# Second layer of a two-layer vision block: value copies on two engines, finer spreads, projection ends in the values' banks

## What was changed

The copies of the values out of PSUM are split: ScalarE copies the even heads, VectorE the odd heads (`dve_values`, a new semaphore `v_odd`). A spread can be called one pass at a time, and ScalarE's order puts single passes between its value copies, and passes for the next image's pair 2 between the copies of units 4 and 5. The projection's results 6 to 8 go to bank 2 of `OB` and to the two banks of the values, so the next image's first unit finds other results in its banks. VectorE does all transpositions of a weight pair before the centrings. GpSimd scales pair 2 before it waits for unit 3. Residual loads take 2 DMA commands a pair instead of 3, stores 3 instead of 4, and the order of commands changes.

```diff
+        PB = OB[0:6] + [OB[2]] + VB + OB[3:6]
+        AFTER = [None] * 6 + [2, None, None, 3, 4, 5]
+        BANK_OF = [0, 1, 6, 9, 10, 11]
+        VB_USES = [7, 8]
...
-        def act_spread(act, i, g, hp, k):
+        def act_spread(act, i, g, hp, k, last=None):
...
-            for last in range(2):
+            for last in (range(2) if last is None else (last,)):
...
             for kb in range(V_BANKS):
                 if kb >= 2:
                     pe.wait_ge(v_ready, V_BANKS * (2 * i + g) + kb - 1)
+                    pe.wait_ge(v_odd, V_BANKS * (2 * i + g) + kb - 1)
                 elif g == 0:
-                    at(pe, v_ready, V_BANKS * 2 * i - 1 + kb)
+                    at(pe, res_done, LEAD + PROJ * (i - 2) + VB_USES[kb] + 1)
...
         def act_values(act, i, g, kb):
...
-            for par in range(2):
-                rows64 = slice(64 * par, 64 * par + 64)
-                copy = act.activation(vbd[rows64, n0:n1, :, HD * par:HD * (par + 1)],
-                                      VB[kb % 2][rows64, 0:(n1 - n0) * CH]
-                                      .rearrange("p (n h d) -> p n h d", h=NHP, d=HD), ACT.Copy)
-            copy.then_inc(v_ready, 1)
+            dst, src = values_of(g, kb, 0)
+            act.activation(dst, src, ACT.Copy).then_inc(v_ready, 1)
+
+        def dve_values(dve, i, g, kb):
+            dve.wait_ge(v_raw, V_BANKS * (2 * i + g) + kb + 1)
+            if kb == 0:
+                at(dve, o_raw, NU * UB * (i - 1) + NU // 2 * UB * (g + 1))
+            dst, src = values_of(g, kb, 1)
+            dve.tensor_copy(dst, src).then_inc(v_odd, 1)
...
         def pe_unit(pe, i, u):
...
                 if k < 6:
-                    pe.wait_ge(res_done, LEAD + PROJ * i - 5 + k)
+                    pe.wait_ge(res_done, LEAD + PROJ * (i - 1) + BANK_OF[k] + 1)
...
-        def pe_proj(pe, i):
+        def pe_proj(pe, i, front):
...
-                if j >= 6:
-                    pe.wait_ge(res_done, LEAD + PROJ * i + j - 5)
+                if AFTER[j] is not None:
+                    pe.wait_ge(res_done, LEAD + PROJ * i + AFTER[j] + 1)
+                if PB[j] in VB:
+                    kb = V_BANKS - 2 + VB.index(PB[j])
+                    last = i + 1 if front else i
+                    pe.wait_ge(v_ready, V_BANKS * (2 * last + 1) + kb + 1)
+                    pe.wait_ge(v_odd, V_BANKS * (2 * last + 1) + kb + 1)
...
# SyncE's image: order of DMA commands
                 load_for_residual(i, 2)
+                store(i, 1)
                 if norms:
                     load_for_norm(i + 2, 5)
-                store(i, 1)
+                load_for_residual(i, 3)
                 if norms:
                     load_for_norm(i + 2, 6)
-                load_for_residual(i, 3)
-                if norms:
                     load_for_norm(i + 2, 7)
...
# VectorE's image
+            def values_and_turn(i, g, i_turn, g_turn, hp):
+                for n, k in enumerate(ORDER):
+                    dve_values(dve, i, g, 2 * n)
+                    dve_turn(dve, i_turn, g_turn, hp, k)
+                    dve_values(dve, i, g, 2 * n + 1)
...
-                turn(i, 1, 0)
                 if front:
-                    for jp in range(2):
+                    values_and_turn(i + 1, 0, i, 1, 0)
+                else:
+                    turn(i, 1, 0)
+                turn(i, 1, 1)
+                if front:
+                    for jp in range(JP):
                         dve_centre(dve, i + 1, jp)
-                for n, k in enumerate(ORDER):
-                    dve_turn(dve, i, 1, 1, k)
-                    if front:
-                        dve_centre(dve, i + 1, 2 + n)
-                if front:
-                    for jp in range(5, JP):
-                        dve_centre(dve, i + 1, jp)
-                    dve_total(dve, i + 1, 0)
+                        if jp == 5:
+                            dve_total(dve, i + 1, 0)
+                    dve_reciprocal(dve, i + 1, 0)
+                    dve_total(dve, i + 1, 1)
+                    dve_reciprocal(dve, i + 1, 1)
                 add(i, 3)
-                if front:
-                    dve_total(dve, i + 1, 1)
-                    for n in range(2):
-                        dve_reciprocal(dve, i + 1, n)
                 add(i, 4)
                 add(i, 5)
...
-                for pr in range(4):
-                    if front and pr < NHP:
-                        turn(i + 1, 0, PAIRS_IN_TURN[pr])
-                    dve_residual(dve, i, pr)
...
+                values_and_turn(i + 1, 1, i + 1, 0, 2)
+                dve_turn(dve, i + 1, 0, 0, ODD)
+                dve_turn(dve, i + 1, 0, 0, EVEN_A)
+                dve_residual(dve, i, 0)
+                dve_turn(dve, i + 1, 0, 0, EVEN_B)
+                dve_turn(dve, i + 1, 0, 1, ODD)
+                dve_residual(dve, i, 1)
+                dve_turn(dve, i + 1, 0, 1, EVEN_A)
+                dve_turn(dve, i + 1, 0, 1, EVEN_B)
+                dve_residual(dve, i, 2)
+                dve_residual(dve, i, 3)
...
# ScalarE's image
+                passes = [(k, last) for k in ORDER for last in range(2)]
                 for b in range(UB):
                     act_copy(act, i, 2, b)
-                for n, k in enumerate(ORDER):
-                    if front:
-                        act_values(act, i + 1, 0, n)
-                    act_spread(act, i, 1, 1, k)
                 if front:
-                    for kb in range(KINDS, V_BANKS):
+                    for kb in range(V_BANKS):
                         act_values(act, i + 1, 0, kb)
+                        act_spread(act, i, 1, 1, *passes[kb])
                     act_exp(act, i + 1, 0)
                     act_exp(act, i + 1, 1)
-                for u in (3, 4, 5):
-                    for b in range(UB):
+                    copies = [(u, b) for u in (3, 4, 5) for b in range(UB)]
+                    for n, (u, b) in enumerate(copies):
                         act_copy(act, i, u, b)
-                if front:
-                    for n, k in enumerate(ORDER):
-                        act_values(act, i + 1, 1, 2 * n)
-                        act_spread(act, i + 1, 0, 2, k)
-                        act_values(act, i + 1, 1, 2 * n + 1)
-                    for hp in (0, 1):
-                        for k in ORDER:
-                            act_spread(act, i + 1, 0, hp, k)
+                        if 4 <= n < 8:
+                            act_spread(act, i + 1, 0, 2, *passes[n - 4])
+                    act_spread(act, i + 1, 0, 2, EVEN_B)
+                    for kb in range(V_BANKS):
+                        act_values(act, i + 1, 1, kb)
+                        act_spread(act, i + 1, 0, 0, *passes[kb])
+                    for k in ORDER:
+                        act_spread(act, i + 1, 0, 1, k)
                     for k in ORDER:
                         act_spread(act, i + 1, 1, 2, k)
...
```

More of the change, by code:

```diff
@@ L753, in outlook_layer @@
         t_ready = sem("t_ready")
-        v_raw, v_ready = sem("v1_raw"), sem("v1_ready")
+        v_raw, v_ready, v_odd = sem("v1_raw"), sem("v1_ready"), sem("v1_odd")
         o_raw, copied, folded = sem("o1_raw"), sem("copied"), sem("folded")
@@ L841, in pool_pool @@
                 at(pool, a_raw, JP * i)
-                past(pool, out_stored[1], 64 * 2 * (i - 1))
+                past(pool, out_stored[1], 48 * 2 * (i - 1))
             at(pool, pooled_ready, n)
@@ L860, in pe_logits @@
                     pe.wait_ge(v_ready, 2 * V_BANKS * i + V_BANKS - 1 + jp)
+                    pe.wait_ge(v_odd, 2 * V_BANKS * i + V_BANKS - 1 + jp)
                 else:
@@ L971, in pe_values, with values_of @@
                 mm.then_inc(v_raw, 1)
+        def values_of(g, kb, par):
+            n0 = V_TILES * g + VB_TILES * kb
+            n1 = min(n0 + VB_TILES, V_TILES * (g + 1))
+            rows64 = slice(64 * par, 64 * par + 64)
+            return (vbd[rows64, n0:n1, :, HD * par:HD * (par + 1)],
+                    VB[kb % 2][rows64, 0:(n1 - n0) * CH].rearrange("p (n h d) -> p n h d", h=NHP, d=HD))
         def act_values(act, i, g, kb):
@@ L976, in act_values @@
                 at(act, o_raw, NU * UB * (i - 1) + NU // 2 * UB * (g + 1))
-            n0 = V_TILES * g + VB_TILES * kb
-            n1 = min(n0 + VB_TILES, V_TILES * (g + 1))
-            for par in range(2):
-                rows64 = slice(64 * par, 64 * par + 64)
-                copy = act.activation(vbd[rows64, n0:n1, :, HD * par:HD * (par + 1)],
-                                      VB[kb % 2][rows64, 0:(n1 - n0) * CH]
-                                      .rearrange("p (n h d) -> p n h d", h=NHP, d=HD), ACT.Copy)
-            copy.then_inc(v_ready, 1)
+            dst, src = values_of(g, kb, 0)
[6 more added lines that the diff above has]
+            dve.tensor_copy(dst, src).then_inc(v_odd, 1)
         def pe_unit(pe, i, u):
             g = u // 3
```

(98 more changed lines are left out.)

## The computation

```python
def _L1_conv_ref(x, Wv, Wa, ba, Wp, bp):      # x is _gn(x); 6 heads of 32; K=3, stride 2, KK=9
    v = x @ Wv
    patches = ...                              # 3x3 patches of v, stride 2: (B, 28*28, 9, 6, 32)
    pooled = x.reshape(Bn, h, 2, w, 2, C).mean(axis=(2, 4))
    a = pooled.reshape(Bn, h * w, C) @ Wa + ba
    a = softmax(a.reshape(Bn, h * w, 6, 9, 9) * SCALE, axis=-1)
    out = jnp.einsum('bnhpq,bnqhd->bnphd', a, patches)
    acc = ...                                  # the nine outputs added back at their 3x3 places
    return acc[:, 1:57, 1:57, :] @ Wp + bp
# x = x + _L1_conv_ref(_gn(x), ...)
```

## The kernel as it stood

| | |
|---|---|
| median of 3 runs | 7319.52 us (7316.79 to 7329.01) |
| the profiled execution: time, span | 7325.19 us, 7323.4 us |
| busy over the span: TensorE, its weight loads | 90%, 69% |
| busy over the span: VectorE, ScalarE, GpSimd | 70%, 58%, 26% |
| second layer (4050 to 7310 us): TensorE, VectorE, ScalarE, GpSimd busy | 2668.69, 1915.54, 2026.92, 1375.75 us of 3260 us |
| granted TensorE clock there, share of full speed | 0.90 |

### Its profile

The page is one execution under the profiler, slowest core; times in us unless marked ns, Lnnn a source line. Parts: engine busy times, 40 slices in busy tenths (PEclk is TensorE's granted clock), DMA queues, the critical chain, the costliest instruction groups (busy, mean ns, idle before and its releaser), DMA issues. The chain is left out here.

```text
span 7323.4 us, 187238 instructions
## 1 busy us (share of the span) xinstructions
PE 6566.9 (90%) x67716; PEld 5018.4 (69%) x67716; DVE 5147.1 (70%) x7926; ACT 4245.3 (58%) x11171; POOL 1929.6 (26%) x2511
## 2 busy tenths in 40 slices
PE   7999999999999999999999668888888888888887
PEld 5777777777777777777677457666666766666666
DVE  6787878888787888878787546556655565656555
ACT  4555555555555555555555356666666666666665
POOL 1111111111111111111111244444444444444442
PEclk9999999999999999999999888999989999899999
DMA  1212111121211112121111123233333333333233
GB/s 33 53 26 53 26 39 39 26 53 26 53 26 42 37 26 53 26 53 26 46 33 26 44 48 73 70 77 81 81 71 81 81 81 81 81 72 73 71 78 84
DMA packets 569765, 393.12 MB, mean 54 GB/s; under 512 B 417747, under 2 KB 566132, under 8 KB 566325
## 3 DMA queue, kind: packets, MB, share of 16 engines
q1 hardware_dynamic: 569396, 387.26, 21.6%
HBM read 233.02 MB, written 154.14 MB: 53 GB/s over the span
## 5 line engine op out<-in xcount | busy, mean ns | idle before, releaser
L358 POOL TENSOR_TENSOR prob<-prob,rtotal 128x1176 f32<-128x1176 f32 x256 | 559.1, 2184 | 3570.8 <-DVE rtotal L353 3570.8
L927 ACT ACTIVATE z<-a 32x126 f32<-32x126 f32 (+1 forms) x4608 | 1218.2, 296 | 273.8 <-DVE t L948 173.4
L948 DVE STREAM_TRANSPOSE t<-z 128x1536 f32<-128x1536 f32 x576 | 1010.7, 1782 | 405.0 <-ACT z L927 403.9
L240 PE MATMUL l_bank<-xn,wqkv 96*128 96x392 f32 (+1 forms) x3072 | 1080.0, 498 | 45.5 <-ACT q L251 41.9
L967 PE MATMUL l_bank<-wv,xn 96*64 96x96 f32 x14336 | 765.7, 277 | 272.7 <-ACT vbd L981 245.1
L1004 PE MATMUL l_bank<-t,vbd 128*64 128x144 f32 (+2 forms) x12288 | 840.3, 300 | 184.9 <-DVE rb L1098 109.9
L1004 PEld LDWEIGHTS l_bank<-t,vbd 128*64 128x64 f32 x12288 | 783.9, 143 | 250.4 <-DVE rb L1098 119.2
L967 PEld LDWEIGHTS l_bank<-wv,xn 96*64 96x64 f32 x14336 | 738.2, 160 | 295.4 <-ACT vbd L981 266.6
L240 PEld LDWEIGHTS l_bank<-xn,wqkv 96*128 96x128 f32 (+1 forms) x3072 | 569.7, 189 | 533.1 <-ACT q L251 62.0
L274 PE MATMUL l_bank<-wqkv,xn 96*128 96x192 f32 (+1 forms) x4096 | 782.3, 332 | 0.0
L392 ACT ACTIVATE pt<-l_bank 128x384 f32<-128x384 f32 x1024 | 474.7, 489 | 526.5 <-PE l_bank L367 526.2
(11 more groups left out here) (104 smaller groups left out, 9633.2 us busy)
## 6 DMA issues: line engine op xcount, KB each, us to landing
x<-in_x SPq DMA_DIRECT2D x32, 2352.0 KB, 13.0
x_scratch<-x SPq DMA_DIRECT2D x32, 2352.0 KB, 11.8
pooled<-x_scratch SPq DMA_DIRECT2D x512, 147.0 KB, 3.0
rb<-x_scratch SPq DMA_DIRECT2D x128, 392.0 KB, 3.5
out<-rb SPq DMA_DIRECT2D x128, 294.0 KB, 3.0
out<-rb SPq DMA_DIRECT2D x384, 98.0 KB, 2.7
rb<-x_scratch SPq DMA_DIRECT2D x256, 98.0 KB, 3.5
wqkv<-in_w_qkv SPq DMA_DIRECT2D x1, 436.5 KB
```

The costliest lines, as they stand in the source:

```text
L240: mm = pe.matmul(QK[n % 2][:, 0:ROW], wqkv[0:rows, kc, n * 128:(n + 1) * 128], xn[0:rows, s, kc, :, 0:NTOK], start=(kc == 0), stop=(kc == ...
L358: pool.tensor_tensor(pr, pr, rtotal[:, :].unsqueeze(2).broadcast_to([128, PAIRS * HEADS, NTOK]), ALU.mult).then_inc(prob_ready, 1)
L927: act.activation(diagonal, src[:, qy, p0:p1, :, :], ACT.Copy).then_inc(signal, 1)
L948: dve.transpose(t[:, hp, REGION[k]:REGION[k] + NCOL * 32].rearrange("p (y x l b) -> p x y b l", y=K, l=32, b=2), z[:, k, :].rearrange("p ( ...
```

## Timing with the edit

New time over old: 1.0802, so slower.

The changed kernel takes 7909.51 us (median of 4 runs, 7900.86 to 7918.74) against 7321.42 us before: a ratio of 1.0802, with a 95% interval of 1.0784 to 1.0821. The loss is 588 us, 18.4 us for each of the 32 images of the second layer. The first layer is the same in both.

The account below looks back on a forecast made before the run. TensorE with the engines freeing its banks bounds an image (93.2 us, at most 13.8 to win); 4 + 1.5 - 3 - 1 = 1.5 us an image, times 31 about 46 us, so 7273 us, range 7140 to 7350 us.

Parts of the forecast that it names:

- the residuals' term: First unit's wait for residuals: its banks end earlier and the load comes earlier, 1.5 us an image won.
- The other side named in the prediction: ScalarE starts second-half values 3 us late, late transpositions eat the gain: 2 us an image lost, about 7380 us; slower 0.25.
- Logits: TensorE's logits: three centring waits of about 1 us become one of some 4 us, 1 us an image lost.
- Values, second half: Second half's value copies: the first stands behind pair 2's spreads, which wait for scaled weights, 3 us an image lost.
- Values, first half: First half's value copies: VectorE does one beside ScalarE's, though spreads between often wait for a transposition, 4 us an image won.

## Review

### Why the prediction was wrong

The forecast was 7273 us, 0.6% faster; the kernel took 7909.51 us, 8% slower and far outside the range.

**The main cause was not in the sum: merged DMA commands that land late.** Each residual pair is now loaded by two commands and stored by three, and the merged one describes its memory side as a view of 2 x 64 rows, so that its outermost, slowest dimension is 2. With these commands split again, and everything else as changed, the kernel took 7532.2 us; merging them alone in the kernel before made 7326.72 us, as measured beside it, into 7703.71 us. So this part costs 377 us of the 588, either way. Splitting the commands but giving each a view of 2 x 32 rows took 7926.98 us, so the loss lies neither in the number of commands nor in the bytes of one, but in the slowest dimension of 2. In the chain of work that ended last, in one image, a store landed after 7.21 and 10.98 us where it took 2.48 and 3.42 us before. The Trainium skill states the rule: its page "DMA: Bandwidth & Descriptors", in "Rules for kernel authors", says that an outermost dimension of size c below 16 confines the whole DMA to at most c of the 16 engines. The runs agree: 7532.2 us with 64 rows outermost and 7926.98 us with 2, and the profile's packet counts fit 16 small packets for a half command with 64 rows outermost and 2 for one with 2 outermost. In the last 2.68 us of the landing of 10.98 us the 16 DMA engines were busy 0.14 of the time, as much as 2.2 engines. Which engines carried which command, no run here shows.

**The step that failed for it** is the residuals' term: "with an earlier load I estimate 1.5 us won", and that saved DMA commands count only there. Projection and units 0 to 2 together went from 35.07 to 48.80 us an image, 13.7 us lost. The prediction rightly saw that the last residuals wait for store, then load. But it put nothing into the sum for longer landings, though the commands in that very chain had got a new shape.

**The other side named in the prediction** was 7380 us: ScalarE starts the second half's values late, behind the spreads of pair 2, and late transpositions eat the rest. With the commands split the kernel took 7532.2 us, 2.8% over the kernel before, so that side had the sign right for what is left, but not the size. So without the DMA commands the forecast of faster would have been wrong too. Of the 206 us left, the one cause shown is the order of centrings, 97 us, which the forecast had counted under the logits.

**Logits: right mechanism, mis-sized.** "One wait of some 4 us instead: 1 us lost": the wait was 4.01 us, but the stage lost 3.8 us with split commands (16.42 to 20.22) and 2.6 us in the whole change. The waits for centring alone rose about as forecast, from 2.9 to 4.0 us an image (30.9 and 35.2 us in 1000 us), but they are not all. Waits of 5.6 us in 1000 us for value copies came between the first of them, 0.6 us an image. And TensorE's matmuls behind the wait run slower: the logits' matmuls were busy 468.9 us in the whole run, 436.4 us before, 1.0 us an image. The three come to 2.7 us. TensorE's clock was granted 1.00 in the 1.85 us before the wait and 0.50, the lower level of 1.2 GHz, in the first 3.37 us after it. With the centrings mixed in between the transpositions again and the DMA commands split the kernel took 7435.31 us instead of 7532.2, so there this order alone costs 97 us.

**Values, second half: right direction, too small, and its price is conditional.** "I estimate 3 us lost there": 4.1 us were lost (13.81 to 17.87). On ScalarE in the changed kernel the first spread of pair 2 waits for the scaled weights, and the spreads follow between the copies of the units, with the first value copy (vbd) behind them all:

```profile
5161.24 1.94 ACT L932 ACTIVATE z<-a 32x126 f32<-32x126 f32 x6 [3.64 <-POOL a L917]
5163.20 0.39 ACT L1039 ACTIVATE y<-l_bank 128x256 f32<-128x256 f32 x1
...
5168.60 1.27 ACT L932 ACTIVATE z<-a 32x126 f32<-32x126 f32 x4
5169.89 0.56 ACT L992 ACTIVATE vbd<-l_bank 64x480 f32<-64x480 f32 x1
```

Yet with the commands split and those spreads put back after the copies the kernel took 7535.02 us, no less than the 7532.2 us without: the stage won 2.75 us and the projection lost 2.3 us. The projection started earlier, but the first residual was added hardly earlier (in one image 35.9 us after the start of unit 3, 36.4 us without), and TensorE waited for VectorE's value copies instead, 49.4 us in 1000 us where it had been 14.2. So the delay is real, and moving the spreads alone only moved the wait.

**Values, first half: right direction, half the size.** "I estimate 4 us won": 2.2 us were won (17.85 to 15.64). Two copies now run side by side, but the next copy on ScalarE stands behind a spread that waits for a transposition, as foreseen; the trace still shows TensorE waiting 2.29 us there.

**Sum by stages** (after less before): values +4.1 and -2.2, logits +2.6, projection and units 0 to 2 +13.7, units 3 to 5 +0.1, together 18.3 us an image (95.57 us in the mean before; the one image that the forecast read took 93.2 us); the measured loss is 588 / 32 = 18.4 us. Another cut of the same 18.3 us shows time lost besides the waits. Between 4600 and 7000 us a matmul took 2017.88 us / 27288 = 73.9 ns in the mean before and 1791.29 us / 22962 = 78.0 ns after, at a granted clock of 0.91 and 0.83. At 1088 matmuls an image that is 4.4 us, about a quarter of the loss, with the same matmuls; it is an estimate, since the profile models the ends of matmuls.

**What stays open.** With the commands split and the centrings mixed in again the kernel is still 113 us slower than before, 3.5 us an image: values +3.5 and -1.85, logits +1.5, projection and units +0.25. By the same estimate most of it is slower matmuls again: between 4600 and 7000 us one took 2021.30 us / 26435 = 76.5 ns in the mean at a granted clock of 0.89, 2.7 us an image more than before. Which part of the change causes it is not shown. The projection's ends in the values' banks, the order of the DMA commands and GpSimd's earlier scaling were not tried by themselves, nor was the split of the value copies.

### What to carry to other kernels

A DMA command saved is only a gain if the command that remains lands as fast: look at the slowest dimension of both of its sides (here 2 against 64), above all where a buffer is stored and loaded again in turn, since each late landing counts there. Price a change of engine orders by stages, and follow each wait that you take away to the next one: one of the two orders put back here won 97 us, the other won 2.75 us an image in one stage, lost 2.3 us in the next, and left the time as it was. And price a wait of TensorE above its own length, since the matmuls after it may run at the lower clock, as they did here after waits of 4 us.

### What the runs showed of the hardware

- Stores of a residual pair whose last command holds 98 KB landed in 2.20 and 4.43 us with 64 rows outermost in it and in 6.74 and 8.84 us with 2 x 32 rows, in the chains of work that ended last.
- The other loads of the same queue came late too: those of 147 KB landed in 3.6 us in the median, 3.0 us before, 3.5 us with the commands merged alone and 3.1 us with them split again. GpSimd waited 215.7 us for them in 1000 us, 118.8 us before.
- After a wait of 4.24 us in the second half of the values, 40 matmuls took 3.47 us at a granted clock of 0.50; the 80 before it took the same 3.47 us at 1.00. Windows of the changed kernel, first these two stretches (start and end, length; busy time and count of TensorE, weight loads, VectorE, ScalarE, GpSimd; granted clock, share of the DMA engines, GB/s):

```profile
5162.80:5166.20 3.40, 3.40 (x84) 3.28 (x80) 0.51 (x2) 3.18 (x14) 1.92 (x4) 1.00 0.13 45
5170.50:5173.97 3.47, 3.47 (x40) 3.18 (x40) 1.80 (x2) 2.20 (x7) 3.13 (x4) 0.50 0.02 5
...
5132.75:5134.60 1.85, 1.85 (x16) 1.06 (x16) 1.85 (x2) 0.51 (x2) 0.00 (x0) 1.00 0.00 0
5138.63:5142.00 3.37, 3.37 (x18) 2.02 (x20) 1.18 (x2) 0.00 (x0) 0.00 (x0) 0.50 0.02 5
```

The last two rows are the logits before and after the wait of 4.01 us.
